# Results scattered to token order, GpSimd additions, and the halves of the rotation exchanged by DMA

### What does this kernel compute?

```python
# x: (2, 2048, 128) float32; 4096 tokens of 128 channels
xn  = layernorm(x)
# attention in chunks of 64 tokens, 16 heads of 8 channels
q, k, v = split(xn @ w_attn.T);  q, k = rope(q), rope(k)
att = softmax(q @ k.T / sqrt(8)) @ v  @ w_proj.T
# rope: concat([x1*cos + x2*sin, -x1*sin + x2*cos]) over the two halves of 4 channels
# experts: 8 of them, hidden size 512, the two best of each token
topv, topi = top_k(xn @ gate_w + gate_b, 2);  topw = softmax(topv)
ffn = sum over the two: topw * (gelu(xn @ w1[e] + b1[e]) @ w2[e] + b2[e])
out = x + att + ffn
```

### Which lines change?

Six things change.

- The attention pipeline runs to iteration 18, stands still with its tiles in flight, all experts run, and it goes on; the seams no longer interleave. The exponential moves to the copy of the transposed scores, and one ScalarE pass falls away.
- Each slot's row carries its token's index beside its weight (130 elements in place of 129). GpSimd scatters each expert tile's results straight to token order with it; empty slots have an index out of bounds.
- `xs` has eight buffers in place of four. An `xs` buffer is free only when the scatter that reads its index has landed.
- The results come back by plain loads of 8, 8, 8, 4, 2 and 2 tiles, and GpSimd adds them.
- The shuffle on VectorE becomes eight DMAs of 16 partitions each, for each pair of tiles, issued by SyncE behind what it issued before.
- Loops are unrolled.

```diff
+RING, XS_RING = 4, 8
-ROW = C + 1
+ROW = C + 2
+LAG, EXPERTS_LAG = 4, 3
+EXPERTS_BEHIND = 18
+GROUPS = (0, 8, 16, 24, 28, 30, TILES)
...
+        def everything(attention, experts, between):
+            for n in range(-2, TILES + LAG):
+                for part in range(4):
+                    attention(n, part, lambda s: 0 <= n - s < TILES)
+                between(n)
+                if n == EXPERTS_BEHIND:
+                    for k in range(SLOT_TILES + EXPERTS_LAG):
+                        experts(k, lambda s: 0 <= k - s < SLOT_TILES)
...
 # SyncE, after the loads of x, the constants and the expert weights
+            def swap_halves(pair):
+                sp.wait_ge(sines_done, pair + 1)
+                wait_from(sp, rot_done, pair)
+                for d in range(HD):
+                    sp.dma_start(sw[d:P:HD, :, :], rp[(d + HD // 2) % HD:P:HD, 1, :, :]).then_inc(sw_done, 16)
+            PAIRS_BEFORE = (EXPERTS_BEHIND + 2) // 2 + 1
+            for pair in range(PAIRS_BEFORE):
+                swap_halves(pair)
             for h in range(2):
-                sp.wait_ge(scattered[h], 16 * TOP_K * HALF)
+                sp.wait_ge(scattered[h], 16 * TILES)
+            for q in range(SLOT_PAIRS):
+                for m in (2 * q - XS_RING, 2 * q - XS_RING + 1):
+                    if m >= 0:
+                        sp.wait_ge(res_out[m % RING], 16 * (m // RING + 1))
+                load_slots(q)
+            swap_halves(PAIRS_BEFORE)
+            for r in range(RING):
+                sp.wait_ge(res_out[r], 16 * ((SLOT_TILES - 1 - r) // RING + 1))
+            for g in range(len(GROUPS) - 1):
+                ts = slice(GROUPS[g], GROUPS[g + 1])
+                for k in range(TOP_K):
+                    sp.dma_start(got[k][:, ts, :], y_t[k][:, ts, :]).then_inc(got_in[g], 16)
+                if PAIRS_BEFORE + 1 + g < TILES // 2:
+                    swap_halves(PAIRS_BEFORE + 1 + g)
...
 # GpSimd, after the slot scatters
-            for t in range(TILES):
-                ...
-                for k in range(TOP_K):
-                    pool.indirect_dma_start(got[k][:, t, :], None, yg_dram, ...pos[:, k, t:t + 1]...)
+            for m in range(SLOT_TILES):
+                u, w = m % XS_RING, m % RING
+                pool.wait_ge(scaled, m + 1)
+                pool.indirect_dma_start(y_dram, bass.IndirectOffsetOnAxis(ap=xs[:, u, ICOL:ROW].bitcast(I32), axis=0),
+                                        ys[:, w, :], None, bounds_check=TOP_K * TOKENS - 1,
+                                        oob_is_err=False).then_inc(res_out[w], 16)
+            for g in range(len(GROUPS) - 1):
+                ts = slice(GROUPS[g], GROUPS[g + 1])
+                pool.wait_ge(got_in[g], 32)
+                pool.tensor_tensor(got[1][:, ts, :], got[0][:, ts, :], got[1][:, ts, :], ALU.add).then_inc(part_done, 1)
+                pool.wait_ge(part_done, g + 1)
+                pool.wait_ge(acc_done, GROUPS[g + 1])
+                pool.tensor_tensor(acc[:, ts, :], acc[:, ts, :], got[1][:, ts, :], ALU.add).then_inc(tile_done, 1)
...
 # ScalarE
-                    act.copy(pT[:, b, :, :], t_ps[:, :, :]).then_inc(pT_ready, 1)
+                    act.activation(pT[:, b, :, :], t_ps[:, :, :], ACT.Exp, scale=SCALE).then_inc(pT_ready, 1)
...
-                    act.activation(pr[:, a, :, :], pr[:, a, :, :], ACT.Exp, scale=SCALE).then_inc(exp_done, 1)
...
 # VectorE
-                    dve.stream_shuffle(sw[:, :, :], rp[:, 1, :, :], SWAP).then_inc(sw_done, 1)
...
+                        dve.wait_ge(sw_done, 16 * HD * (pair + 1))
                         dve.tensor_tensor(rot[:, pair % 2, :, :], rp[:, 0, :, :], sw[:, :, :], ALU.add).then_inc(rot_done, 1)
```

More of the change, by code:

```diff
@@ L46 @@
 SLOTS = SLOT_PAIRS * 2 * P
-ROW = C + 1
+RING, XS_RING = 4, 8
+ROW = C + 2
+WCOL, ICOL = C, C + 1
+NOWHERE = 1 << 20
 FAR = -3.0e38
@@ L57 @@
 K_SUM = K_START + SLOT_TILES
[L58 removed]
+K_TOKEN = K_SUM + GRP + GRP // 2
+K_ALL = K_TOKEN + TOP_K * TILES
 W_B1, W_2, W_B2 = F, F + FC, F + FC + FC * C
@@ L83, in constants @@
         k[CHUNK * r:CHUNK * (r + 1), K_SUM + GRP // 2 + HD * r:K_SUM + GRP // 2 + HD * (r + 1)] = 1.0
+    for c in range(TOP_K):
+        k[:, K_TOKEN + c * TILES:K_TOKEN + (c + 1) * TILES] = c * TOKENS + np.arange(TILES)[None, :] * P + row[:, None]
     return k
@@ L206, in build @@
             sem("t_done"), sem("pT_ready"), sem("y_done"), sem("yT_ready"), sem("o_done"), sem("acc_done"))
-        xs_in = [sem(f"xs_in{b}") for b in range(2)]
+        xs_in = [sem(f"xs_in{b}") for b in range(XS_RING // 2)]
         xsT_done, xsT_ready, wl_ready = sem("xsT_done"), sem("xsT_ready"), sem("wl_ready")
[L210 to L215, removed]
+        biased, scaled = sem("biased"), sem("scaled")
+        h_done, hT_ready, yy_done = sem("h_done"), sem("hT_ready"), sem("yy_done")
+        res_out = [sem(f"res_out{b}") for b in range(RING)]
+        got_in = [sem(f"got_in{g}") for g in range(len(GROUPS) - 1)]
         part_done, tile_done, out_done = sem("part_done"), sem("tile_done"), sem("out_done")
@@ L252, in wait_from @@
         def wait_from(eng, semaphore, value):
-            if not isinstance(value, int) or value > 0:
+            if value > 0:
                 eng.wait_ge(semaphore, value)
[L257 to L267, removed]
@@ L333, in _ @@
[L333 to L347, removed]
@@ L349, in _, with load_slots @@
[L349 to L356, removed]
+            def load_slots(q):
+                sp.dma_start(xs[:, 2 * q % XS_RING:2 * q % XS_RING + 2, :], xg_t[:, 2 * q:2 * q + 2, :]).then_inc(
+                    xs_in[q % (XS_RING // 2)], 16)
@@ L370, in _, with write_index @@
                 pool.tensor_tensor(mshift[:, ts], nmean[:, ts], rstd[:, ts], ALU.mult).then_inc(mshift_ready, 1)
+            def write_index(k):
+                return pool.tensor_copy(xn[:, :, ICOL:ROW].bitcast(I32),
+                                        kc[:, K_TOKEN + k * TILES:K_TOKEN + (k + 1) * TILES].rearrange("p (t a) -> p t a", a=1))
+            pool.wait_ge(consts_in, 16)
+            write_index(0).then_inc(indexed, 1)
+            pool.wait_ge(indexed, 1)
             pool.wait_ge(pos_ready, 1)
@@ L380, in scatter @@
             def scatter(k, h):
-                for t in range(h * HALF, (h + 1) * HALF):
+                for t in range(h * TILES // 2, (h + 1) * TILES // 2):
                     pool.indirect_dma_start(xg_dram, bass.IndirectOffsetOnAxis(ap=pos[:, k, t:t + 1], axis=0),
@@ L393, in _ @@
+                pool.tensor_copy(xn[:, ts, ICOL:ROW].bitcast(I32),
+                                 kc[:, K_TOKEN + TILES + ts.start:K_TOKEN + TILES + ts.stop].rearrange("p (t a) -> p t a", a=1)
+                                 ).then_inc(reindexed, 1)
                 pool.wait_ge(second_weights, h + 1)
+                pool.wait_ge(reindexed, h + 1)
                 scatter(1, h)
[L397 to L402, removed]
@@ L453, in route_counts, with scores @@
                     pe.wait_ge(route, ROUTE_READ)
[L455 to L463, removed]
+            def scores(m, groups):
+                here = P * (m % 2)
+                for g in groups:
+                    gs = slice(GRP * g, GRP * (g + 1))
+                    for c in range(2):
+                        cs = slice(CHUNK * c, CHUNK * (c + 1))
+                        ks = slice(here + CHUNK * c, here + CHUNK * (c + 1))
+                        mm = pe.matmul(s_ps[cs, NJ * g:NJ * (g + 1), :], rot[gs, m // 2 % 2, 0, ks], km[gs, m // 2 % 2, :, ks],
+                                       start=True, stop=True)
+                return mm
@@ new lines, in attention @@
+            def attention(n, part, has):
+                if n == -2 and part == 0:
+                    pe.wait_ge(wT_copied, WT_COPIES)
+                if part == 0:
+                    if has(1):
+                        pe.wait_ge(km_ready, 2 * ((n - 1) // 2) + 2)
+                        wait_from(pe, sub_done, n - 1)
+                        scores(n - 1, (0, 2)).then_inc(s_half, 1)
+                    if n % 2 == 0 and has(-2):
+                        pair = (n + 2) // 2
+                        wait_from(pe, prod_done, pair)
+                        for s in range(2):
+                            mm = pe.matmul(qk2_ps[:, s, :], wqk[:, s, :], xnT[:, 2 * pair * P:2 * (pair + 1) * P], start=True, stop=True)
+                        mm.then_inc(qk_done, 1)
+                if part == 1:
+                    if has(2):
+                        wait_from(pe, vbd_ready, n - 2)
+                        pe.matmul(v_ps[:, 0, :], xnT[:, (n - 2) * P:(n - 1) * P], wv[:, :], start=True, stop=True).then_inc(v_done, 1)
+                    if has(1):
+                        pe.wait_ge(s_half, n)
+                        scores(n - 1, (1, 3)).then_inc(s_done, 1)
+                if part == 2 and has(2):
+                    pe.wait_ge(sub_done, n - 1)
+                    wait_from(pe, pT_ready, n - 2)
```

(202 more changed lines are left out.)

148 lines of the change are left out of this document (29 added, 119 removed).

### What did one profiled run look like?

How to read it: one execution, slowest core, us unless ns; L and a number is a source line. 1 busy time by engine, 2 the same in 40 slices (tenths; PEclk the granted TensorE clock), 3 DMA queues, 4 the chain that set the end, 5 groups by cost and what they waited for, 6 DMA issues and landing times. The chain is left out here.

```text
span 397.3 us, 10728 instructions
## 1 busy us (share of the span) xinstructions
PE 320.7 (81%) x3808; PEld 262.5 (66%) x3808; DVE 289.9 (73%) x618; ACT 241.7 (61%) x719; POOL 133.7 (34%) x147
## 2 busy tenths in 40 slices
PE   0865499888896086999999999999968997798882
PEld 0853256555554076999999999999944675555561
DVE  5877798999997045666666666666765799999895
ACT  3811346677675044677787887878665566656660
POOL 3500047777777500000000000000004777777740
PEclk9995559999999559999999999999997789989896
DMA  8999951111111101122222222222201123223321
GB/s 234 213 184 145 322 155 54 57 55 51 52 55 57 56 12 28 54 66 70 70 65 69 75 75 66 68 70 71 63 29 33 50 68 79 73 71 81 82 68 54
DMA packets 48705, 32.80 MB, mean 83 GB/s; under 512 B 4080, under 2 KB 45456, under 8 KB 48656
## 3 DMA queue, kind: packets, MB, share of 16 engines
q1 hardware_dynamic: 44560, 23.72, 25.7%
q0 software_dynamic: 4096, 8.43, 7.4%
HBM read 16.40 MB, written 15.73 MB: 81 GB/s over the span
## 5 line engine op out<-in xcount | busy, mean ns | idle before, releaser
L409 POOL DMA_INDIRECT sb_xn<-slot_results,sb_pos x32 | 30.9, 966 | 175.5 <-DMA slot_results<-sb_ys 166.1
L649 ACT ACTIVATE sb_hT<-t_ps,sb_wl 128x128 f32<-128x128 f32 x252 | 71.8, 368 | 27.0 <-PE t_ps L544 27.0
L383 POOL DMA_INDIRECT slot_rows<-sb_xn,sb_pos x64 | 62.1, 971 | 53.8 <-DVE sb_late L843 34.7
L957 DVE COPY sb_wl<-sb_expert_weights 128x1156 f32 x71 | 54.2, 763 | 27.0 <-issue 27.0
L467 PE MATMUL s_ps<-sb_km,sb_rot 32*64 32x256 f32 x512 | 47.6, 443 | 29.6 <-DVE sb_probs L931 29.4
L555 PE MATMUL y_ps<-sb_wl,sb_hT 128*128 128x128 f32 x504 | 66.8, 276 | 1.2 <-DVE sb_ys L975 0.6
L544 PE MATMUL t_ps<-sb_xsT,sb_wl 128*128 128x128 f32 x504 | 66.8, 276 | 0.1
L555 PEld LDWEIGHTS y_ps<-sb_wl,sb_hT 128*128 128x128 f32 x504 | 61.4, 192 | 1.8 <-issue 0.9
L544 PEld LDWEIGHTS t_ps<-sb_xsT,sb_wl 128*128 128x128 f32 x504 | 61.2, 192 | 0.4 <-DVE sb_xsT L967 0.3
L631 ACT COPY sb_probsT<-t_ps 128x1024 f32<-128x1024 f32 x32 | 32.4, 1013 | 30.0 <-PE t_ps L496 30.0
L640 ACT ACTIVATE sb_probs<-sb_probs 128x1024 f32<-128x1024 f32 x32 | 33.8, 1056 | 20.3 <-DVE sb_probs L931 20.3
(11 more groups left out here) (104 smaller groups left out, 449.1 us busy)
## 6 DMA issues: line engine op xcount, KB each, us to landing
slot_rows<-sb_zeros SPq DMA_DIRECT2D x1, 4644.0 KB, 32.9
sb_xs<-slot_rows SPq DMA_DIRECT2D x36, 129.0 KB, 2.2
slot_results<-sb_ys SPq DMA_DIRECT2D x35, 128.0 KB, 1.8
sb_expert_weights<-in_L_ffn_w SPq DMA_DIRECT2D x1, 2048.0 KB, 36.3
sb_expert_weights<-in_L_ffn_w SPq DMA_DIRECT2D x8, 256.0 KB, 5.8
out<-sb_acc SPq DMA_DIRECT2D x16, 128.0 KB
sb_acc<-in_L_attn_x SPq DMA_DIRECT2D x3, 384.0 KB, 5.9
slot_rows<-sb_xn,sb_pos POOLq DMA_INDIRECT x64, 2.3
```

The lines of the kernel that those rows point to most:

```text
L383: pool.indirect_dma_start(xg_dram, bass.IndirectOffsetOnAxis(ap=pos[:, k, t:t + 1], axis=0), xn[:, t, :], None).then_inc(scattered[h], 16)
L409: pool.indirect_dma_start(got[k][:, t, :], None, yg_dram, bass.IndirectOffsetOnAxis(ap=pos[:, k, t:t + 1], axis=0)).then_inc(gathered[m % ...
L649: ins = act.activation(hT[:, a, f, :], hidden_bank(n, a, f), ACT.Gelu, bias=wl[:, (u - 1) % RING, W_B1 + f:W_B1 + f + 1])
L957: dve.tensor_copy(wl[:, u:u + 1, :], wall[:, bass.ds(e, 1), :]).then_inc(wl_ready, 1)
```

### How long did it take before?

| what | value |
|---|---|
| median time | 397.83 us |
| profiled execution: its own time, span of its trace | 399.16, 397.3 us |
| TensorE, VectorE busy in the span | 320.7, 289.9 us |
| ScalarE, GpSimd busy in the span | 241.7, 133.7 us |
| slot scatters: count, mean ns of one, issue to landing | 64, 971, 2.3 us |
| gathers of results: count, mean ns of one | 64, 966 and 979 |
| first and last slot scatter start | 54.14, 134.92 us |
| `xs` load, `ys` store: issue to landing | 2.2, 1.8 us |
| first and last `max` subtraction of the first 16 tiles (VectorE, L931) | 44.33, 125.04 us |
| last subtraction of all | 383.15 us |
| first copy of an expert tile's rows (VectorE, L967) | 140.17 us |
| one expert tile to the next in steady state (TensorE, L534, 222.50 to 224.39) | 1.89 us |
| one pair of tiles in the first attention (L931, 96.37 to 107.05) | 10.68 us |

### What was predicted before the run?

The prediction took three stages to bound the kernel in turn: routing and slot scatters, experts on TensorE, second attention on VectorE. Experts start near 166 us and end at 315; 80 more give 395 us, range 383 to 409.

### Faster or slower?

Change in run time: +14.1%.

The changed kernel is clearly slower: the ratio to before is 1.141, with a 95% interval of 1.135 to 1.148. The two runs behind it took 452.07 and 453.39 us; two more fell in a slower state of the chip, at a lower granted clock (465.49 and 466.06), and are left out of the ratio. The profiled execution took 452.07 us, its span is 450.3 us.

A forecast was written before the change was run, and what follows sets the result against it.

The forecast's parts named there:

- The first exchange stands behind the weight loads: Start: SyncE issues weight loads until 50.3 us, so the first rotated pair comes at 56 to 57 instead of 32.5.
- The stretch of routing: Start, on VectorE: the remaining 21 us of routing up to the slots, moving them from 53.2 to about 79 us.
- The 18 tiles of attention hide before that: First attention: its 18 tiles finish before the scatters let the experts start near 166 us, so they add no time.
- the forecast round of 5.4 us: Exchange of halves for one pair: eight issues of about 0.43 us and a landing of about 2.
- The 166 of the prediction: Start of the experts: near 166 us instead of 140, plus 26, after GpSimd's scatters, which take as long as before.
- The experts at 2.0 us a step: Expert stage: 73 steps at 2.0 us, 149 with a slow start against about 154 before, minus 5, ending at 315.
- The forecast's terms for it: Expert row-buffer ring: three steps, 2.8 us to the scaled result, 2.3 scatter and 2.2 load must fit seven steps.
- The second attention at 80 us behind the experts: After the experts: 14 tiles, thirteen intervals of about 5.1, 4.5 to restart, 9.5 at the end; 80 us against 103.
- GpSimd's gathers and VectorE's additions: Second attention: GpSimd's chain of gathers is gone, and two additions of 0.415 us a tile leave VectorE.
- The way that the forecast named as the strongest to the slower side: Expert ring: longer scatter, with bounds check and VectorE's weight copies beside it, stretches it to 2.15 us a step, ending at 406.
- one shuffle in the second attention: Second attention: the shuffle of 0.73 us a pair leaves VectorE, though exchanges of 5.4 us may give that part back.

### Why was the prediction wrong?

The main cause of the loss is the exchange of halves by eight DMAs. With VectorE's shuffle put back alone, the kernel took 395.2 us instead of 452 to 453, a little less than before the change (ratio 0.989). The prediction was 395 us for the whole change, 383 to 409 its range, and slightly faster its direction. It missed by 57 us; that the kernel without the exchange measures 395 as well is chance, since its stages differ from the forecast ones by up to 23 us. The steps in turn:

**The first exchange stands behind the weight loads: right in kind, its first figure by luck.** The forecast put the first rotated pair at 56 to 57 us and the slots near 79. They came at 56.3 and 81.5, and the scatters started 28 us later than before. But the exchange took 7.8 us and not the 5.4 of the forecast, and it began at 48.5 and not at 50.3. The sum as written (50.3, 5.4, and 20.7 of routing) gives 55.8 and 76.4. The stretch of routing grew to 25.2 us, because VectorE waited 3.44 us in it for the second pair's exchange.

**"The 18 tiles of attention hide before that": wrong, and this is the step that failed.** The forecast had the scatters' end open the experts at 166. They did end near 167. But SyncE had the exchanges of 11 pairs to issue ahead of the first row load, which so came at 188.7, and the first expert transpose came at 191.2 instead of 139.7. The forecast put the wait for each pair at nothing in this stage, without a reason: VectorE has only about 4.2 us of other work between sending a pair's products and needing them back, less than even the forecast round of 5.4 us. That round, too, was mis-sized: issues of 0.43, taken from the issue of another small DMA, and a landing of 2. It measured 7.8 us: 4.93 for the eight issues, 2.9 for the last to land. VectorE waited 2.3 us for a pair on average and 3.6 at most, and a pair of tiles took 13.4 us in place of 10.7. The margin was small: with one DMA a pair VectorE's `max` subtraction for the last of the 18 tiles started at 160.1, only 6 us ahead of the forecast's 166; in the changed kernel at 185.4.

The waits also cost clock. In the first attention the mean granted clock of TensorE, whose levels are 1.2 and 2.4 GHz, was 1.00 in steady state before and 0.85 after, in a stretch where TensorE sat idle behind VectorE's stalls; with one DMA a pair it was 1.00 again. At the lower level the four projection matmuls of a pair took 2.0 us instead of 1.1. Against the kernel with one DMA a pair (10.1 us a pair), 2.0 of the 3.3 us more are VectorE's wait for the exchange, and most of the rest is longer waiting for TensorE's results; how much of that rest is clock was not separated.

**The two parts of the exchange's cost overlap.** With the shuffle for the first two pairs only, the scatters started at 55.9, nearly as before, and the first expert transpose moved 15 us earlier, to 176.1: the slow pairs held it. With one DMA for each pair and the same bytes (the halves left unexchanged), it moved 23 us earlier, to 168.1, where the late scatters held it. With both gone it moved 48 us, to 143.1. The 166 of the prediction was thus the right answer to the first part alone.

The Trainium skill, in "DMA: Bandwidth & Descriptors", section "Rules for kernel authors", advises to coalesce many small transfers into one large one and says that under 64 KB one pays "mostly overhead". The runs agree: eight DMAs of 32 KB a pair against one of 256 KB are 450.3 against 413.1 us of span.

**The experts at 2.0 us a step: the mechanism right, the size low.** The forecast was 149 us for the stage, 5 less than before; it took 157.7, 3 more than before, which is 2.16 a step over its 73 steps. The loop from row load to result scatter and back to the load turned in 8.4 us for four tiles. The forecast's terms for it (2.8 to the scaled result, 2.3 for the scatter, 2.2 for the load) give 7.3. The main missing part is about 0.75 us from the scaled result to the start of GpSimd's scatter; scatter and load took 0.14 and 0.17 longer. The bounds check does not explain the 0.75 by itself: two scatters with the same check stood only 0.30 us apart where their results were ready. With 12 row buffers instead of 8, and the shuffle on VectorE, the stage took 138.6 us, close to TensorE's own 1.89 a tile.

**The second attention at 80 us behind the experts: wrong.** It took 101.5 us. The forecast was 4.5 to restart, thirteen intervals of 5.1 from tile to tile, and 9.5 from the last subtraction to the end. The restart took 3.5. The intervals were 6.2, which is 15 us of the miss, and here the exchange is the cause: with the shuffle put back alone they were 5.2, with one DMA a pair 4.8, and the stage took 87.4 and 83.2 us. The end took 16.8 us in the changed kernel and in both of these, 7 more than forecast, and 14.2 before the change. Of the 16.8, SyncE waits 5.3 us for TensorE's sequencer behind the last store, where it waited at most 0.4 before. GpSimd's gathers and VectorE's additions did go away as forecast, but the exchange gave nearly all of that back (101.5 against 103.3 before).

**The way that the forecast named as the strongest to the slower side** was the expert ring at 2.15 a step, with 406 us. The ring did come to that, and it explains 9 of the 55 us between the forecast and the span of the trace. The start of the experts explains 25 and the second attention 21: the way that mattered was the exchange on VectorE's path, which the forecast had priced only at the start and as part of one shuffle in the second attention.

**The rest of the change is a gain.** Without the exchange it is worth about 1% (ratio 0.980 to 0.997), and with four more row buffers 6.6% (373.4 us, ratio 0.934). No run separates the pause of the attention, the moved exponential and GpSimd's scatters and additions from each other.

### What carries over to other kernels?

An engine's short pass can be moved to DMA only if the whole round (every issue on the queue, then the landing of the last) fits under the work that its in-order engine still has; multiply the time of one issue by their number, and take it from DMAs of the same shape (0.59 us here, where another small DMA had 0.43). Look at what the issuing queue does at that moment: a small DMA that is needed early must not stand behind bulk loads on it. When a ring's buffers come free at the end of a longer chain (here a scatter's landing), count the turn against the buffers: 8.4 us in four tiles bound a stage that TensorE could do in 1.89 a tile, and four more buffers were worth 22 us.

### What did the runs show of the hardware?

- SyncE took a median of 0.59 us to issue a DMA of 16 strided partitions and 32 KB, and 0.46 for one of 128 partitions and 256 KB: the smaller transfer was no cheaper to issue.
- Behind a 4.7 MB store of zeros, issuing the next load (2 MB) held SyncE for 21.7 us, and 24.3 and 24.6 in two other runs. That the bytes queued ahead hold it is inferred; no run left them out.
- An indirect scatter of GpSimd that waited for its data started 0.77 us behind the end of the ScalarE instruction that made them. Where the data stood ready, 0.30 us lay between two scatters, with a bounds check on the indices or without.
- Those scatters with the check took 1.17 us in the median, but 0.98 in all nine that ran beside no weight copy of VectorE; beside one they took 0.98 to 1.53. The slot scatters without the check took 0.97. So the check is not shown to cost GpSimd time.
- GpSimd's addition of 128x1024 float32 took 2.2 to 2.4 us.
- In all five traces of the changed structure SyncE waits 5.3 us for TensorE's sequencer at the very end. From the trace after (what was waited for, total, times, longest):

```profile
SPq L93 <- PEq L93: 5.3, 1, 5.3
```

TensorE's last matmul ended some 8 us before that wait did. What its sequencer does in that time was not tried and stays open.
